# A three-layer gated graph network: reset and update gates by Strassen's seven block products

### What does this kernel compute?

```python
def _gru_cell(inp, h, w_ih, w_hh, b_ih, b_hh):
    gi = inp @ w_ih.T + b_ih
    gh = h @ w_hh.T + b_hh
    i_r, i_z, i_n = jnp.split(gi, 3, axis=-1)
    h_r, h_z, h_n = jnp.split(gh, 3, axis=-1)
    r = jax.nn.sigmoid(i_r + h_r)
    z = jax.nn.sigmoid(i_z + h_z)
    n = jnp.tanh(i_n + r * h_n)
    return (1.0 - z) * n + z * h
...
h = jnp.maximum(_layernorm(x, axis=-1), 0.0)
for i in range(3):
    m = jnp.einsum('bnd,de->bne', h, weight[i])
    aggr = jnp.einsum('bst,bsd->btd', A, m)      # A = (adj != 0)
    h = _gru_cell(aggr, h, w_ih, w_hh, b_ih, b_hh)
return x + h
```

### Which lines change?

Write the gates as a 2 by 2 block product: rows r and z of the weights, columns state h and aggregate a; the operands are h and a, each in two halves of tokens (t0 and t1, 256 nodes each). The eight block products (each 12 matmuls of 256 columns here) become seven. The weight side needs the sums S2 (wx_z + wh_z, called form 0), form 1 (form 0 less wh_r), form 2 (wx_r less form 1) and S3 (wh_r less wh_z), made once per layer. The data side needs, per item, T1 = h(t1) - h(t0), T3 = a(t1) - h(t1), T2 = T3 + h(t0) and T4 = a(t0) - T2, each split into a high part (ScalarE) and a low part (GpSimd). The first product is copied from PSUM to PSUM and the fifth to SBUF (ScalarE), and VectorE forms two sums of products (u4 and z2). The low part of the state and, in the first layer, the sum of the state's parts go from VectorE to GpSimd. The update of the state is done for both feature halves at once, in three operations of 1,024 elements; pre_sb now shares n_sb and dif_sb shares r_sb, and the second candidate bank is the second half of the aggregate's. The candidate keeps its 24 matmuls of 512 columns. Scales of the parts change (2^11 to 2^3, 2^2 to 2).

Core of the diff:

```diff
-        pre_sb = sb("pre_sb", [P, DC, N], F32)
-        dif_sb = sb("dif_sb", [P, DC, N], F32)
-
-
-        agg_ps = [bank(f"agg_ps{j}", [P, N], F32) for j in range(DC)]
-        r_ps = bank("r_ps", [P, N], F32)
-        z_ps = bank("z_ps", [P, N], F32)
-        in_ps = bank("in_ps", [P, N], F32)
-        hn_ps = bank("hn_ps", [P, N], F32)
-        turn_ps = [bank(f"turn_ps{i}", [P, 512], F32) for i in range(2)]
-
-
-        prod_ps = [r_ps, z_ps, in_ps, hn_ps, turn_ps[0], turn_ps[1]]
-        wmax_turn_ps = agg_ps[0]
-        wmax_all_ps = agg_ps[1]
+        pre_sb = n_sb
+        dif_sb = r_sb
+
+        t_sb = sb("t_sb", [P, FORMS, DC, HN], F32)
+        t_hi = sb("t_hi", [P, FORMS, DC, HN], F16)
+        t_lo = sb("t_lo", [P, FORMS, DC, HN], F16)
+
+
+        agg_ps = bank("agg_ps", [P, DC, N], F32)
+        a_ps = bank("a_ps", [P, DC, HN], F32)
+        b_ps = bank("b_ps", [P, DC, HN], F32)
+        p_ps = bank("p_ps", [P, DC, HN], F32)
+        hn_ps = [bank(f"hn_ps{j}", [P, N], F32) for j in range(DC)]
+        in0_ps = bank("in0_ps", [P, N], F32)
+        in_ps = [in0_ps[:, :], agg_ps[:, 1, :]]
+
+
 ...
 # GpSimd
+            def sum_h0(p, m, first=False):
+
+                if not first:
+                    pool.wait_ge(h_lo_ready, items(p - 1, ITEMS - 2 + m))
+                pool.wait_ge(turned[m], turns(p, 0))
+                pool.tensor_tensor(hT[m][:, :, :], hT_hi[m][0][:, :, :], hT_lo[m][0][:, :, :],
+                                   ALU.add).then_inc(h0_summed, 1)
+
+            def state_lo(p, q):
+                l, m = q // 2, q % 2
+                pool.wait_ge(h_hi_ready, items(p, q))
+                pool.tensor_tensor(hT_lo[m][(l + 1) % 2][:, :, :], hT[m][:, :, :], hT_hi[m][(l + 1) % 2][:, :, :],
+                                   ALU.subtract).then_inc(h_lo_ready, 1)
+
+            def t1_low(p, q):
+
+                pool.wait_ge(t1_hi_ready, items(p, q))
+                pool.tensor_tensor(t_lo[:, 0, :, :], t_sb[:, 0, :, :], t_hi[:, 0, :, :],
+                                   ALU.subtract).then_inc(t1_lo_ready, 1)
+
+            def t_low(p, q, k):
+
+                pool.wait_ge(t_hi_ready, sums(p, q, k))
+                pool.tensor_tensor(t_lo[:, k, :, :], t_sb[:, k, :, :], t_hi[:, k, :, :],
+                                   ALU.subtract).then_inc(t_lo_ready, 1)
+
 ...
+            def item(p, q, first, last):
+                l = q // 2
+                if not (first and q == 0):
+                    state_lo(*before(p, q))
+                for k in range(1, FORMS):
+                    t_low(p, q, k)
+                if first and q == 0:
+                    rstd(0, 1)
+                if first and q % 2 == 1 and l + 1 < LAYERS:
+                    for k in range(FORMS - 1):
+                        form_low(l + 1, k)
+                if l == 1 and not last:
+                    rstd(p + 1, q % 2)
+                if q == 0:
+                    sum_h0(p, 1, first)
+                if q == ITEMS - 1 and not last:
+                    sum_h0(p + 1, 0)
+                if q < ITEMS - 1 or not last:
+                    t1_low(*following(p, q))
+
 ...
 # ScalarE
+                act.wait_ge(m1_ready, items(p, q))
+                if first and q == 0:
+                    act.wait_ge(b_covered, 1)
+                act.activation(b_ps[:, :, :], a_ps[:, :, :], ACT.Copy).then_inc(m1_copied, 1)
+                t_high(p, q, 1)
+                t_high(p, q, 2)
+                act.wait_ge(m5_ready, items(p, q))
+                act.activation(m5_sb, p_ps[:, :, :], ACT.Copy).then_inc(m5_copied, 1)
+                t_high(p, q, 3)
+                if l == LAYERS - 1 and not last:
                     act.wait_ge(ln_centered, graphs(p + 1, m))
                     ln_hi(m)
-                gates(p, q, 0, first, last)
 ...
+                act.wait_ge(r1_ready, items(p, q))
+                r_gate(a_ps, 0, r1_sig)
 ...
+                elif q < ITEMS - 1 or not last:
+                    t1_high(*following(p, q))
+                act.wait_ge(r2_ready, items(p, q))
+                r_gate(p_ps, 1, r2_sig)
+                act.wait_ge(z2_ready, items(p, q))
+                z_gate(z2_sb, 1, z2_sig)
+                for j in range(DC):
+                    act.wait_ge(pre_ready, halves(p, q, j))
+                    act.activation(n_sb[:, j, :], pre_sb[:, j, :], ACT.Tanh,
+                                   bias=bih_sb[:, 2 * DC + j:2 * DC + j + 1],
+                                   scale=gate_unscale[:, 0:1]).then_inc(n_tanh, 1)
+                if first and q % 2 == 1 and l + 1 < LAYERS:
 ...
+                act.wait_ge(z1_ready, items(p, q))
+                z_gate(b_ps, 0, z1_sig)
 ...
 # VectorE
+            def t1_sum(p, q):
+
+                l, m = q // 2, q % 2
+                if l == 0:
+                    dve.wait_ge(h0_summed, graphs(p, m))
+                dve.tensor_tensor(t_sb[:, 0, :, :], hT[m][:, :, HN:N], hT[m][:, :, 0:HN],
+                                  ALU.subtract).then_inc(t1_ready, 1)
+
+            def t32_sum(p, q):
+
+                m = q % 2
+                dve.scalar_tensor_tensor(out=t_sb[:, 2, :, :], in0=agg_ps[:, :, HN:N], scalar=AGG_SCALE / H_SCALE,
+                                         in1=hT[m][:, :, HN:N], op0=ALU.mult, op1=ALU.subtract).then_inc(t_ready, 1)
+                dve.wait_ge(t_ready, sums(p, q, 1))
+                dve.tensor_tensor(t_sb[:, 1, :, :], t_sb[:, 2, :, :], hT[m][:, :, 0:HN],
+                                  ALU.add).then_inc(t_ready, 1)
+
+            def t4_sum(p, q):
+
+                dve.wait_ge(t_ready, sums(p, q, 2))
+                dve.scalar_tensor_tensor(out=t_sb[:, 3, :, :], in0=agg_ps[:, :, 0:HN], scalar=AGG_SCALE / H_SCALE,
+                                         in1=t_sb[:, 1, :, :], op0=ALU.mult, op1=ALU.subtract).then_inc(t_ready, 1)
+
+            def low_agg(p, q, j):
+
+                dve.scalar_tensor_tensor(out=agg_lo[:, j, :], in0=agg_ps[:, j, :], scalar=AGG_SCALE / H_SCALE,
+                                         in1=agg_hi[:, j, :], op0=ALU.mult,
+                                         op1=ALU.subtract).then_inc(agg_lo_ready, 1)
+
+            def gate_n(p, q, j):
+
+                dve.wait_ge(hn_ready, halves(p, q, j))
+                dve.scalar_tensor_tensor(out=pre_sb[:, j, :], in0=hn_ps[j][:, :], scalar=bhn[:, j:j + 1],
+                                         in1=r_sb[:, j, :], op0=ALU.add, op1=ALU.mult).then_inc(gated, 1)
 
             def pre_n(p, q, j):
 
-                dve.wait_ge(r_sig, halves(p, q, j))
-                dve.wait_ge(hn_ready, halves(p, q, j))
-                dve.scalar_tensor_tensor(out=pre_sb[:, j, :], in0=hn_ps[:, :], scalar=bhn[:, j:j + 1],
-                                         in1=r_sb[:, j, :], op0=ALU.add, op1=ALU.mult).then_inc(gated, 1)
                 dve.wait_ge(in_ready, halves(p, q, j))
                 dve.wait_ge(gated, halves(p, q, j))
-                dve.tensor_tensor(pre_sb[:, j, :], in_ps[:, :], pre_sb[:, j, :], ALU.add).then_inc(pre_ready, 1)
-
-            def update(p, q, j):
+                dve.tensor_tensor(pre_sb[:, j, :], in_ps[j], pre_sb[:, j, :], ALU.add).then_inc(pre_ready, 1)
+
+            def update(p, q):
 
                 l, m = q // 2, q % 2
-                dve.wait_ge(n_tanh, halves(p, q, j))
-                if l == 0:
-                    dve.wait_ge(h0_summed, graphs(p, m))
-                    dve.scalar_tensor_tensor(out=dif_sb[:, j, :], in0=hT[m][:, j, :], scalar=1.0 / H_SCALE,
-                                             in1=n_sb[:, j, :], op0=ALU.mult, op1=ALU.subtract).then_inc(dif_ready, 1)
-                else:
-                    dve.tensor_tensor(dif_sb[:, j, :], hT[m][:, j, :], n_sb[:, j, :],
-                                      ALU.subtract).then_inc(dif_ready, 1)
-                dve.wait_ge(z_sig, halves(p, q, j))
-                dve.wait_ge(dif_ready, halves(p, q, j))
-                dve.tensor_tensor(dif_sb[:, j, :], z_sb[:, j, :], dif_sb[:, j, :], ALU.mult).then_inc(zdif_ready, 1)
-                dve.wait_ge(zdif_ready, halves(p, q, j))
-                dve.tensor_tensor(hT[m][:, j, :], n_sb[:, j, :], dif_sb[:, j, :], ALU.add).then_inc(h_new, 1)
-
-            def update_lo(p, q, j):
-                l, m = q // 2, q % 2
-                dve.wait_ge(h_hi_ready, halves(p, q, j))
-                dve.scalar_tensor_tensor(out=hT_lo[m][(l + 1) % 2][:, j, :], in0=hT[m][:, j, :], scalar=H_SCALE,
-                                         in1=hT_hi[m][(l + 1) % 2][:, j, :], op0=ALU.mult,
-                                         op1=ALU.subtract).then_inc(h_lo_ready, 1)
+                dve.wait_ge(n_tanh, halves(p, q, DC - 1))
+                dve.scalar_tensor_tensor(out=dif_sb[:, :, :], in0=n_sb[:, :, :], scalar=H_SCALE, in1=hT[m][:, :, :],
+                                         op0=ALU.mult, op1=ALU.subtract).then_inc(dif_ready, 1)
+                dve.wait_ge(z2_sig, halves(p, q, DC - 1))
```

(178 more changed lines are left out.)

225 lines of the change are left out of this document (138 added, 87 removed).

### What did one profiled run look like?

One profiled execution on the slowest core, in us unless ns is written; L12 is line 12 of the kernel. 1 busy time (PEld: TensorE's weight loads), 2 busy tenths in 40 slices (PEclk: granted clock), 3 DMA queues, 4 the chain that ended last, 5 costly groups with the idle time before them and its releaser, 6 DMA issues.

```text
span 1855.2 us, 22402 instructions
## 1 busy us (share of the span) xinstructions
PE 1845.9 (99%) x8547; PEld 841.2 (45%) x8547; DVE 1220.1 (66%) x2033; ACT 700.9 (38%) x1008; POOL 33.5 (2%) x42
## 2 busy tenths in 40 slices
PE   9999999999999999999999999999999999999998
PEld 5444444444444444444444444444444444444443
DVE  7666666666666666666666666666666666666655
ACT  4343333433333343333333334333343333433333
POOL 0000000000000000000000000000000000000000
PEclk9999999999999999999999999999999999999999
DMA  5424242232423333242333422333324242241311
GB/s 166 113 46 125 57 113 68 61 108 64 117 57 83 87 79 102 59 106 61 79 102 79 102 56 69 103 78 102 79 45 122 59 110 71 56 113 36 78 46 46
DMA packets 337750, 153.16 MB, mean 83 GB/s; under 512 B 270656, under 2 KB 321088, under 8 KB 337728
## 3 DMA queue, kind: packets, MB, share of 16 engines
q1 hardware_dynamic: 337728, 152.88, 32.9%
HBM read 69.47 MB, written 16.78 MB: 46 GB/s over the span
## 4 chain that ended last, share of the span: by engine, by line
PE 99%; DVE 1%; ACT 0%; issue 0%; POOL 0%; POOLq 0%; DVEq 0%
PE agg_ps L727 9%; PE agg_ps L729 9%; PE r_ps L710 4%; PE r_ps L712 4%; PE r_ps L711 4%; PE z_ps L712 4%; PE hn_ps L702 4%; PE z_ps L701 4%; PE z_ps L710 4%; PE hn_ps L701 4%; PE r_ps L702 4%; PE z_ps L711 4%; PE in_ps L712 4%; PE in_ps L711 4%; PE r_ps L701 4%; PE z_ps L702 4%
## 5 line engine op out<-in xcount | busy, mean ns | idle before, releaser
L374 ACT ACTIVATE r_sb<-r_ps,bsum,gate_unscale 128x512 f32<-128x512 f32 x192 | 147.8, 770 | 408.5 <-PE r_ps L712 408.5
L727 PE MATMUL agg_ps<-mask,nat_hi 128*128 128x512 f16 x768 | 291.1, 379 | 0.0
L729 PE MATMUL agg_ps<-mask,nat_lo 128*128 128x512 f16 x768 | 291.1, 379 | 0.0
L505 DVE SCALAR_TENSOR_TENSOR pre_sb<-hn_ps,bhn,r_sb 128x512 f32<-128x512 f32 x192 | 144.0, 750 | 219.3 <-ACT r_sb L374 219.3
L378 ACT ACTIVATE n_sb<-pre_sb,bih_sb,gate_unscale 128x512 f32<-128x512 f32 x192 | 156.0, 813 | 331.6 <-DVE pre_sb L509 331.6
L387 ACT ACTIVATE hT_hi<-hT 128x512 f16<-128x512 f32 x190 | 119.6, 629 | 300.7 <-DVE hT L526 300.7
L531 DVE SCALAR_TENSOR_TENSOR hT_lo<-hT,hT_hi 128x512 f16<-128x512 f32 x190 | 131.6, 692 | 133.2 <-ACT hT_hi L387 133.2
L524 DVE TENSOR_TENSOR dif_sb<-z_sb,dif_sb 128x512 f32<-128x512 f32 x192 | 132.9, 692 | 87.4 <-ACT z_sb L381 77.2
L381 ACT ACTIVATE z_sb<-z_ps,bsum,gate_unscale 128x512 f32<-128x512 f32 x192 | 147.5, 768 | 84.4 <-PE z_ps L712 84.3
L509 DVE TENSOR_TENSOR pre_sb<-in_ps,pre_sb 128x512 f32<-128x512 f32 x192 | 132.8, 692 | 23.6 <-PE in_ps L712 7.1
L520 DVE TENSOR_TENSOR dif_sb<-hT,n_sb 128x512 f32<-128x512 f32 x128 | 88.3, 690 | 88.4 <-ACT n_sb L378 88.4
(11 more groups left out here) (100 smaller groups left out, 2703.2 us busy)
## 6 DMA issues: line engine op xcount, KB each, us to landing
adj_in<-adj SPq DMA_DIRECT2D x32, 1024.0 KB, 8.1
x_in<-x SPq DMA_DIRECT2D x32, 512.0 KB, 3.9
x_out<-x SPq DMA_DIRECT2D x32, 512.0 KB, 3.9
out<-x_out SPq DMA_DIRECT2D x32, 512.0 KB, 2.9
nat_hi<-hT_hi SPq DMA_TRANSPOSE x64, 3.2
nat_lo<-hT_lo SPq DMA_TRANSPOSE x64, 3.2
w_sb<-w_t SPq DMA_DIRECT2D x3, 256.0 KB, 4.8
wih_sb<-wih_t SPq DMA_DIRECT2D x2, 384.0 KB, 4.3
```

Of the source, the lines that this page charges most:

```text
L374: act.activation(r_sb[:, j, :], r_ps[:, :], ACT.Sigmoid, bias=bsum[:, j:j + 1], scale=gate_unscale[:, 0:1]).then_inc(r_sig, 1)
L505: dve.scalar_tensor_tensor(out=pre_sb[:, j, :], in0=hn_ps[:, :], scalar=bhn[:, j:j + 1], in1=r_sb[:, j, :], op0=ALU.add, op1=ALU.mult).the ...
L727: pe.matmul(agg_ps[j][:, :], nat_hi[m][:, j, c, :], mask[m][:, c, :], start=c == 0, stop=False)
L729: mm = pe.matmul(agg_ps[j][:, :], nat_lo[m][:, j, c, :], mask[m][:, c, :], start=False, stop=c == SC - 1)
```

### How fast was the old version?

| quantity | value |
|---|---|
| time, median of 3 runs | 1856.37 us (1856.18 to 1857.57) |
| the profiled execution's own time | 1857.03 us |
| its span | 1855.2 us |
| TensorE busy | 1845.9 us (99%), 8547 matmuls |
| VectorE busy | 1220.1 us (66%) |
| ScalarE busy | 700.9 us (38%) |
| GpSimd busy | 33.5 us (2%) |
| chain that ended last | TensorE 99%, VectorE 1% |
| granted TensorE clock, mean | 0.999 |

### What was expected?

The prediction took a loop from item to item through GpSimd, not TensorE's 17.6 us, to bound the changed kernel: 96 × 18.5 = 1776, plus 36 outside the items and some 10 for weight forms, about 1822 us, range 1745 to 1905.

### Faster or slower?

Slower: a run takes 4.3% more time than it did.

The changed kernel takes 1935.59 us (median of 4 runs, 1932.69 to 1941.56) against 1856.88 us before: a ratio of 1.043, 95% interval 1.040 to 1.045. It is slower.

A forecast was written before the change was run, and what follows sets the result against it.

The forecast's parts named there:

- The price of the short matmuls: On TensorE: 256 columns cost no more than 0.107 us, so an item's 82 × 0.215 makes 17.6 us.
- VectorE's work: On VectorE, with six operand and product sums added: about 15 us of an item's 17.6.
- The loop: From an item's new state to the next, through ScalarE, GpSimd, TensorE and VectorE: 14.3 us without GpSimd, 18.1 with it.
- The estimate of twice VectorE's time for GpSimd: Low parts of the state and T2 on GpSimd: twice VectorE's 1.22 + 0.69 us, putting the loop at 18.1.
- With handovers and some collisions 18.5 us per item: Every item: the 18.1 us loop, raised by handovers and some collisions to 18.5 us.
- 36 us outside the items and some 10 more: Time outside the 96 items: 36 us, plus some 10 for the extra weight forms.
- The way to slower: GpSimd's two loop steps at three times VectorE's price: loop 20.4 us, about 2005 us; slower overall given 0.26.

### Why was the prediction wrong?

**The measured cause.** The change did free TensorE, from 18.9 to 17.8 us an item (one layer of one graph; six make a pair), and then GpSimd kept TensorE from using it. With GpSimd's low parts and its rebuilt state cut to 4 of each 256 or 512 columns and all else kept, the kernel took 1784 us, with TensorE busy throughout in the steady pairs; with them whole it takes 1936. Two places make it slower than before. Four VectorE operations that add the state to the output read two SBUF tiles, ran beside GpSimd's, and took 5.4 us together where they take 2.6 to 2.7 alone; TensorE waited 1.5 us for the sum behind them, in two items of each pair. With one of their inputs moved to PSUM, which leaves the state out of the output, the kernel took 1877 us. And the sum that rebuilds a first layer's state, moved to GpSimd, kept VectorE waiting 3.1 and 1.4 us a pair; with it put back alone the kernel took 1913. With both places mended it took 1847, 0.5% under the 1857 before.

**The price of the short matmuls: nearly right.** The prediction let 256 columns cost half of 512, 0.107 us. A block product of 12 took 1.31 us, not 1.29, which makes 17.8 us an item, not 17.6. VectorE's work came out as predicted too, at 15.3 us an item for 15. ScalarE got six new operations an item (four high parts and two copies of products), not five; nothing hung on it.

**The loop: right.** The prediction said that a loop from one item's new state to the next item's would set the period: 14.3 us on the other engines and twice VectorE's price for two GpSimd steps, 18.1 in all. In items 2 to 4 of the last pair, where no next input is prepared and no output added, nothing collides and the period of 18.05 us stands bare. VectorE's timeline there:

```profile
1869.12 1.23 DVE L724 SCALAR_TENSOR_TENSOR hT<-n_sb,r_sb 128x1024 f32<-128x1024 f32 x1
...
1880.36 0.69 DVE L774 TENSOR_TENSOR stage<-b_ps,stage 128x512 f32<-128x512 f32 x1 [2.64 <-PE b_ps L942]
1880.96 1.40 DVE L702 SCALAR_TENSOR_TENSOR n_sb<-hn_ps,bhn,r_sb 128x512 f32<-128x512 f32 x2
...
1884.55 1.23 DVE L715 SCALAR_TENSOR_TENSOR r_sb<-n_sb,hT 128x1024 f32<-128x1024 f32 x1 [0.99 <-ACT n_sb L555]
1885.91 1.23 DVE L720 TENSOR_TENSOR r_sb<-z_sb,r_sb 128x1024 f32<-128x1024 f32 x1
1887.17 1.23 DVE L724 SCALAR_TENSOR_TENSOR hT<-n_sb,r_sb 128x1024 f32<-128x1024 f32 x1
```

From the end of the new state (1870.35) to z2 (1880.36) pass 10.0 us; the forecast's terms for that stretch, high part, two GpSimd steps and four block products, sum to 10.1. From z2 to the next new state's end (1888.40) pass 8.0; forecast 8.1. The estimate of twice VectorE's time for GpSimd (2.44 and 1.38 us) was a little high: undisturbed it took 2.15 and 1.16, so small handovers are inside the 10.0. With the low part of T2 made ahead of the state's, which shortens this loop, the same items took 17.80 us, TensorE's own price. The Trainium skill, "GPSIMD Engine Reference", states the factor of about two in sections 3.1 and 4.1, not in the section 2.1 that the prediction named. These shapes gave 1.7 to 1.8.

**"With handovers and some collisions 18.5 us per item": this step failed.** It allowed 0.4 us an item for everything that is not the loop. The items averaged 117.06 / 6 = 19.51. Over 96 items the 1.01 us too little are 97 of the 114 us by which the forecast was short. With the two places mended, the average was 111.41 / 6 = 18.57: the forecast fits the kernel without these two. Both could be named beforehand, from the order of the code. The output operations had two inputs in SBUF and stood right in front of u4, a sum of products that TensorE waits for; the rebuilt state stood, in GpSimd's order, behind three low parts, and in VectorE's order in front of z2 and the gates. GpSimd's own time in them was priced only as a term of the loop, not as time taken from VectorE.

**"36 us outside the items and some 10 more": short by 14.** The span less 96 × 19.51 leaves 60 us against the 46 of the forecast. The first pair alone took 133.6 us against 117.06 later, 16.5 more: the weight sums of the later layers are made and split there, TensorE pauses for up to 4.9 us at a time, and its mean granted clock over the first 195 us is 0.94. A further 2 us is the device time over the span. No run took the first pair apart.

**The way to slower was named, with the wrong size for the wrong part.** The prediction said that GpSimd's two steps might cost three times VectorE's price "by waiting behind VectorE's operations", and gave about 2005 us (a loop of 14.3 + 3 × 1.91, and the same 0.4 us of handovers, 20.4 an item). The first step kept its 2.15 us in the steady kernel and the second lengthened in some items only (TensorE's waits for it are 0.4 to 1.4 us); the larger charge came from VectorE's operations that lengthened beside GpSimd, and they lay on another path, through u4. With the low part of T2 made first the kernel took 2011 us, close to that 2005, but not for its reason: the loop was shorter there, and items 0 and 1 lost more than that to longer output operations (6.5 us) and to matmuls at a granted clock of 0.50 after the pauses.

The Trainium skill, "SBUF — State Buffer", section "SBUF: two separate sides", says that a VectorE operation with two SBUF inputs and a GpSimd operation that reads SBUF exclude each other for the length of the instruction, and that the loser blocks. The runs agree with the rule on which operations collide: 1.23 and 1.55 us with two SBUF inputs, 0.68 with one in PSUM, beside the same GpSimd work. It would have pointed to the output operations beforehand. Their size it overstates: if VectorE's four and GpSimd's three low parts had excluded each other for their whole length, they would have filled 2.6 + 3.4 = 6.0 us, and they took 5.5 together.

**What stays open.** With both places mended a pair still takes 4.5 us more than with the small GpSimd operations. Of these, 3.3 us lie in its last two items, which take 18.96 and 19.64 us against 17.53 and 17.80. There VectorE makes the mask and the low part of the next input (1.70 us in place of 1.22), GpSimd's three low parts take 5.3 us in place of 3.4, and TensorE waits 1.4 and 1.0 us for the low part of T2. That this is a third collision is read from the trace; no run took it away.

### What carries over to other kernels?

When work moves to an idle engine, price it three times: its length on the path, its place in the order of the engine that waits for it, and the operations of the neighbouring engine that it holds up. Between GpSimd and VectorE, look first for VectorE operations with two SBUF inputs that stand ahead of something TensorE waits for; one input in PSUM took them out of the collision here. A reordering that shortens the loop has to be judged by what the moved operation now runs beside: the same one cost 75 us with the collision there and nothing without it.

### What did the runs show of the hardware?

- VectorE operations of 512 elements with two SBUF inputs took 0.68 to 0.70 us beside small GpSimd operations and 1.23 to 1.55 beside whole ones; those with one input in PSUM stayed at 0.68 us. GpSimd lost too: three low parts took 4.7 us in place of 3.4.
- GpSimd subtracted 512 elements in 1.16 us and 1,024 in 2.15 undisturbed, against 0.69 and 1.22 for VectorE on such shapes: 1.7 and 1.8 times as long.
- The mask, one input of 2,048 elements from 32-bit integers to 16 bits, also went from 1.22 to 1.36 us on average beside GpSimd, though it has one SBUF input only. Where it and the low part of the next input run, GpSimd's three low parts took 5.3 us in place of 3.4; how much of that is the mask's is not shown.
- After TensorE had paused 3.5 us in the reordered kernel, its granted clock was 0.50 for about 3 us; after the pauses of up to 1.5 us in the changed kernel's steady pairs it stayed at 1.00.
